# First attention core: queries and keys of the second sequence loaded in quarters of four heads instead of whole

## The chip, the cores and the metric

The kernel runs on one core of a Trainium2 chip. The metric is the device time of one execution in microseconds; lower is better. A profiled execution also has a span, from its first recorded instruction to its last, and the times of all rows below count from the start of that span.

## The reference

Four sequences of 512 tokens pass through an embedding and two layers. Each layer is an attention with 16 heads of 16 dimensions followed by a feed-forward block (a mixture of 8 experts in the first layer, dense layers with weights of plus or minus one in the second). The change is in the attention of the first layer, which is causal:

```python
q = split_heads(x @ Wq + bq)
k = split_heads(x @ Wk + bk)
v = split_heads(x @ Wv + bv)
att = jnp.einsum('bhtd,bhsd->bhts', q, k) * (1.0 / math.sqrt(Dh))
att = jnp.where(causal[None, None], att, -jnp.inf)
att = jax.nn.softmax(att, axis=-1)
o = jnp.einsum('bhts,bhsd->bhtd', att, v)
```

The result is projected, normalised and added to the residual.

## The kernel before

The program is a row of stages with a barrier between them. The stage that matters here is `causal_attention_stage`, which runs from about 170 us to 345 us. The stage ahead of it computes queries and keys, splits each into three bf16 parts, and writes them to a DRAM scratch (`Stacks.store`, L683). From there they are read back as stacks of 96 rows (`attn_q`, `attn_k` in the rows, `q[b % 2]` and `k[b % 2]` in the code): two buffers, one for even and one for odd sequences. One stack of one sequence is 1536 KB, one quarter of it (four heads) 384 KB.

The core works through 16 groups: sequence `b = 0..3` times four quads `g` of heads. For a group TensorE first multiplies queries by keys with queries on the partitions (L844, `score`), only to find each row's largest logit; VectorE reduces these scores to minima (L975). The minima are transposed (L854, `turn_minima`), ScalarE and VectorE split them into two bf16 rows (L935, L981), and SyncE writes these rows with two small DMAs (L794, `shift_rows`) into rows 96 and 97 of the query stack. Then TensorE multiplies again with keys on the partitions (L866, `score_by_key`), this time with all 98 rows, so that the maximum is already subtracted; ScalarE takes the exponential (L926), GpSimd masks the diagonal (L821), and TensorE mixes the values (L878). L844 runs seven steps ahead of L866, where a group has four steps. The four engines each have a program order written out by hand, and L866 of a group's first step waits for the two shift DMAs of that group.

SyncE issues all DMAs of this stage, in one program order and on one DMA queue: the shift rows of group 0, both stacks of sequence 1 (`stacks.load`, L687), and then for each group of sequence 0 the store of a quarter of sequence 3 (three DMAs, L683, 768 KB), the shift rows of the next group, and the quarter of sequence 2 that takes the place of the quarter just used (`stacks.load_quad`, L692), the last behind a wait for that group's L866. Groups of sequence 1 do the same with the quarters of sequence 3, without a store. The stacks of sequence 0 are loaded in the stage ahead.

Of the kernel before, what the change touches and what calls it, by code (L numbers as in the profile page):

```python
# [55 lines left out]
class Stage:  # L56
# [18 lines left out]
    def count(self, n):  # L75

        return n + 1 if self.from_one else n
# [583 lines left out]
class Stacks:  # L661
# [37 lines left out]
        pe.wait_ge(self.arrived[b % 2], 16 * self.LOADS * (b // 2 + 1))  # L699

    def wait_quad(self, engine, b, g):
        if b < 2:
            engine.wait_ge(self.arrived[b], 16 * self.LOADS)
        else:
            engine.wait_ge(self.quad_arrived[g], 16 * self.LOADS * (b - 1))


def causal_attention_stage(nc, name, ident, neg_causal, stacks, v_rows, output):
# [4 lines left out]
    QUAD = HEADS // 4  # L713
# [13 lines left out]
    with st:  # L727
# [19 lines left out]
        def place(step):  # L747

            return step // (TPS * QUAD), step // TPS % QUAD
# [36 lines left out]
        with nc.Block() as block:  # L786
            @block.sync
            def _(sp):
                def shift_rows(group):
                    b, g = place(TPS * group)  # L790
                    sp.wait_ge(shift_lo, count(group + 1))
                    for r in range(Stacks.SHIFT):
                        row = q[b % 2][STACK + r:STACK + r + 1, 4 * g:4 * g + 4].rearrange("r j (i t) -> r (j i) t", t=P)
                        sp.dma_start(row, shift[:, group % 2, r]).then_inc(shift_in[group % 2], 16)  # L794

                output.load(sp)
                shift_rows(0)
                stacks.wait_stored(sp, 1)
                stacks.load(sp, 1)
                for group in range(GROUPS):  # L800
                    b, g = place(TPS * group)
                    if b == 0:
                        stacks.store(sp, SEQS - 1, g)
                    if group + 1 < GROUPS:
                        shift_rows(group + 1)
                    if b + 2 < SEQS:
                        sp.wait_ge(keyed, count(KEY_FILLS * (group + 1)))
                        if g == 0:
                            stacks.wait_stored(sp, b + 2)
                        if b:  # L810
                            stacks.wait_quad(sp, b + 1, g)
                        stacks.load_quad(sp, b + 2, g)

            @block.gpsimd
# [1416 lines left out]
```

## Time and profile before

| | |
|---|---|
| time, median of 3 runs | 1279.87 us (1278.29 to 1283.42) |
| time of the profiled execution | 1276.98 us |
| its span | 1275.2 us |
| TensorE matmul busy | 1004.6 us (79%) |
| VectorE busy | 672.2 us (53%) |
| ScalarE busy | 599.8 us (47%) |
| mean granted TensorE clock | 0.932 |

The profiled execution's time is 1.8 us more than its span, and 2.9 us less than the median of the three runs. Busy shares are means over stages that differ; the change touches 170 us to 345 us only.

### The profile page before, as it was taken

To read this page: it belongs to the slowest core of one execution; us is meant where nothing else is said; L and a number is where in the kernel's file an instruction comes from. 1 tells how busy PE (TensorE), PEld (TensorE's weight loads), DVE (VectorE), ACT (ScalarE), POOL (GpSimd) and SP (SyncE) were. 2 spreads that over 40 slices of the span, in tenths; PEclk is the share of its full clock that TensorE was granted. 3 is DMA by queue.
4 is the path that set the end of the run, shared out by engine and by line. 5 is a ranking of instruction groups with operands and counts; after the bars stand their busy time and mean duration, and the time that the engine had idled before them with its cause. 6 is when DMAs were issued, how large, how long until landed. Compare 5 with 4: busy or idle time off the path is not lost. (4 is left out here: it accounts for less than half of the span.)

```text
span 1275.2 us, 24442 instructions
## 1 busy us (share of the span) xinstructions
PE 1004.6 (79%) x8166; PEld 739.5 (58%) x8167; DVE 672.2 (53%) x1917; ACT 599.8 (47%) x1207; POOL 234.5 (18%) x409
## 2 busy tenths in 40 slices
PE   0004856989774299999999748699999999699998
PEld 0003712333363299999999637477777777254554
DVE  2449575777275511111111086799999994733431
ACT  3334334666622043233332243699999994422221
POOL 5003014534431122222222120020000000200000
PEclk9999958999985599999999969799999999799999
DMA  8991956410091265555555239814040002000000
GB/s 306 427 404 36 307 140 169 117 52 2 3 321 42 83 223 172 195 172 180 187 170 196 94 121 293 238 52 101 3 101 2 2 3 59 1 17 0 16 17 17
DMA packets 79854, 160.74 MB, mean 126 GB/s; under 512 B 18956, under 2 KB 59476, under 8 KB 76436
## 3 DMA queue, kind: packets, MB, share of 16 engines
q1 hardware_dynamic: 75252, 147.27, 35.7%
q0 software_dynamic: 4512, 12.33, 3.0%
q8 instruction: 50, 0.82, 0.3%
q14 instruction: 40, 0.33, 0.1%
HBM read 124.90 MB, written 34.47 MB: 125 GB/s over the span
## 5 line engine op out<-in xcount | busy, mean ns | idle before, releaser
L1887 ACT ACTIVATE experts_h_t<-experts_ps_h,b1c 128x128 f32<-128x128 f32 x312 | 89.2, 368 | 223.2 <-PE experts_ps_h L1839 223.2
L1140 ACT ACTIVATE attn_core_prob<-attn_core_neg,attn_core_row_min 128x512 f32<-128x512 f32 x256 | 173.9, 718 | 3.7 <-DVE attn_core_row_min L1184 3.6
L1184 DVE CUSTOM_DVE_ANT_0 attn_core_neg<-attn_core_ps_s,neg_rel 128x512 f32<-128x512 f32 x256 | 168.9, 682 | 12.4 <-PE attn_core_ps_s L1084 10.6
L1093 PE MATMUL attn_core_ps_t<-ident,attn_core_prob 128*128 128x128 f32 x1024 | 159.7, 279 | 0.6 <-ACT attn_core_prob L1140 0.4
L1839 PEld LDWEIGHTS experts_ps_h<-experts_x_t,feed_w_of 128*128 128x128 f32 x1248 | 146.2, 193 | 2.5 <-issue 0.6
L1839 PE MATMUL experts_ps_h<-experts_x_t,feed_w_of 128*128 128x128 f32 x1248 | 146.5, 276 | 0.3 <-DVE experts_x_t L1908 0.3
L1850 PE MATMUL experts_ps_y<-w_all,experts_h_t 128*128 x624 | 141.0, 379 | 0.0
L1093 PEld LDWEIGHTS attn_core_ps_t<-ident,attn_core_prob 128*128 128x128 f32 x1024 | 118.8, 142 | 36.0 <-ACT attn_core_prob L1140 25.1
L975 DVE CUSTOM_DVE_ANT_0 attn_core_junk<-attn_core_ps_s,neg_causal 128x384 bf16<-128x384 f32 (+3 forms) x256 | 109.1, 484 | 45.3 <-PE attn_core_ps_s L844 45.0
L1850 PEld LDWEIGHTS experts_ps_y<-w_all,experts_h_t 128*128 128x128 f32 x624 | 115.6, 190 | 14.1
L926 ACT ACTIVATE attn_core_prob_t<-attn_core_ps_t 128x512 f32<-128x512 f32 (+1 forms) x176 | 90.1, 556 | 61.9 <-PE attn_core_ps_t L866 61.3
L1084 PE MATMUL attn_core_ps_s<-attn_k,attn_q 96*128 96x512 bf16 x256 | 98.9, 388 | 13.9 <-PEq L440 13.9
L2001 PE MATMUL signs_ps_layer<-signs_ga_hi,signs_wb 128*128 128x512 f16 x256 | 97.0, 379 | 0.0
L2001 PE MATMUL signs_ps_layer<-signs_ga_lo,signs_wb 128*128 128x512 f16 x256 | 97.0, 379 | 0.0
L1193 DVE COPY attn_core_prob_t<-attn_core_ps_t 128x512 f32<-128x512 f32 x128 | 87.8, 686 | 1.3 <-PE attn_core_ps_t L1093 1.3
L1908 DVE COPY experts_x_t<-experts_ps_x 128x256 f32<-128x256 f32 x39 | 16.5, 425 | 134.0 <-PE experts_ps_x L1827 134.0
L821 POOL TENSOR_SCALAR_AFFINE_SELECT attn_core_prob_t<-attn_core_prob_t 128x128 f32<-128x128 f32 (+2 forms) x176 | 60.1, 344 | 141.1 <-ACT attn_core_prob_t L926 138.0
L844 PE MATMUL attn_core_ps_s<-attn_k,attn_q 96*128 96x384 bf16 (+3 forms) x256 | 73.5, 326 | 14.6 <-DVE attn_core_mins L990 12.6
L1915 DVE TENSOR_TENSOR experts_y<-experts_ps_y,b2r 128x256 f32<-128x256 f32 x39 | 16.6, 425 | 123.8 <-PE experts_ps_y L1850 123.8
L232 PE MATMUL embed_ps_pmean<-embed_total,embed_ones 128*128 128x1 f32 x2 | 0.6, 348 | 99.9 <-DVE embed_total L214 99.9
L1148 ACT ACTIVATE attn_core_prob_t<-attn_core_ps_t 128x512 f32<-128x512 f32 x128 | 75.7, 591 | 7.5 <-PE attn_core_ps_t L1093 7.3
L1811 POOL DMA_INDIRECT y_rows<-experts_y,scatter_row x39 | 38.5, 988 | 200.0 <-DVE experts_y L1915 200.0
(241 smaller groups left out, 1599.2 us busy)
## 6 DMA issues: line engine op xcount, KB each, us to landing
feed_w_of<-in_L_ffn_w SPq DMA_DIRECT2D x39, 1024.0 KB, 4.8
embed_ring<-in_L_tok_weight SPq DMA_DIRECT2D x16, 2000.0 KB, 15.1
qk_scratch<-attn_qk_parts SPq DMA_DIRECT2D x32, 384.0 KB, 5.0
attn_q<-qk_scratch SPq DMA_DIRECT2D x6, 1536.0 KB, 9.4
attn_k<-qk_scratch SPq DMA_DIRECT2D x6, 1536.0 KB, 15.4
qk_scratch<-attn_qk_parts SPq DMA_DIRECT2D x32, 256.0 KB, 4.5
w_all<-in_L_ffn_w SPq DMA_DIRECT2D x8, 1024.0 KB, 11.9
qk_scratch<-attn_qk_parts SPq DMA_DIRECT2D x32, 128.0 KB, 4.7
```

The lines of the kernel that those rows point to most:

```text
L926: nc.scalar.activation(prob_t[:, step % RING, heads[0]:heads[-1] + 1, 0:width], ps_t[fill % BANKS][:, 0:len(heads) * width].rearrange("p ( ...
L975: nc.vector.tensor_tensor_reduce(junk[:, n % JUNK, 0:width], scores_of(step, j), neg_causal[:, SEQ - width:], 1.0, BIG, ALU.add, ALU.min, ...
L1084: nc.tensor.matmul(ps_s[n % BANKS][:, 0:width[i]], q[b % 2][:, h, i * P:(i + 1) * P], k[b % 2][:, h, 0:width[i]], start=True, stop=True).t ...
L1093: last = nc.tensor.transpose(ps_t[n % BANKS][:, kt * P:(kt + 1) * P], prob[:, slot, kt * P:(kt + 1) * P], ident[:])
L1140: nc.scalar.activation(prob[:, slot, 0:width[i]], neg[:, slot, 0:width[i]], ACT.Exp, bias=row_min[:, slot:slot + 1], scale=-1.0).then_inc( ...
L1148: nc.scalar.activation(prob_t[:, n // 4 % 2, n % 4, 0:width[i]], ps_t[n % BANKS][:, 0:width[i]], ACT.Copy).then_inc(act_copied, 1)
L1184: nc.vector.tensor_tensor_reduce(neg[:, slot, 0:width[i]], ps_s[n % BANKS][:, 0:width[i]], neg_bias[:, lo:lo + width[i]], 1.0, BIG, ALU.ad ...
L1193: nc.vector.tensor_copy(prob_t[:, n // 4 % 2, n % 4, 0:width[i]], ps_t[n % BANKS][:, 0:width[i]]).then_inc(dve_copied, 1)
L1839: last = nc.tensor.matmul(ps_h[s][half][:, m, :], w1_of[:, s, c, at:at + P], x_t[:, s, c, :], start=c == 0, stop=c == DC - 1)
L1850: last = nc.tensor.matmul(ps_y[s][:], h_t[:, s, m, :], w2[:, bass.ds(e, 1), m, :].rearrange("p a n -> p (a n)"), start=m == 0, stop=m == H ...
L1887: last = nc.scalar.activation(h_t[:, s, m, :], ps_h[s][m // PER_BANK][:, m % PER_BANK, :], ACT.Relu, bias=b1c[:, bass.ds(e * HC + m, 1)])
L2001: last = nc.tensor.matmul(ps[m % 4][:], w[:, k, m * P:(m + 1) * P], src[x][:, k, :], start=k == 0 and x == 0, stop=k == chunks - 1 and x == 1)
```

## The change

Sequence 1's stacks are no longer loaded by two DMAs of 1536 KB ahead of the loop. Quarter 0 is loaded there, and quarters 1, 2 and 3 in the iterations of groups 0, 1 and 2, each right behind the shift rows of the next group: eight DMAs of 384 KB. They signal on the semaphores of the quarters, so the counts of all later quarter waits move up by one round, and SyncE now also waits in the groups of sequence 0 for the quarter of sequence 1 before it issues that of sequence 2.

```diff
     def wait_quad(self, engine, b, g):
-        if b < 2:
-            engine.wait_ge(self.arrived[b], 16 * self.LOADS)
+        if b == 0:
+            engine.wait_ge(self.arrived[0], 16 * self.LOADS)
         else:
-            engine.wait_ge(self.quad_arrived[g], 16 * self.LOADS * (b - 1))
+            engine.wait_ge(self.quad_arrived[g], 16 * self.LOADS * b)
...
                 output.load(sp)
                 shift_rows(0)
                 stacks.wait_stored(sp, 1)
-                stacks.load(sp, 1)
+                stacks.load_quad(sp, 1, 0)
                 for group in range(GROUPS):
                     b, g = place(TPS * group)
                     if b == 0:
                         stacks.store(sp, SEQS - 1, g)
                     if group + 1 < GROUPS:
                         shift_rows(group + 1)
+                    if group + 1 < QUAD:
+                        stacks.load_quad(sp, 1, group + 1)
                     if b + 2 < SEQS:
                         sp.wait_ge(keyed, count(KEY_FILLS * (group + 1)))
                         if g == 0:
                             stacks.wait_stored(sp, b + 2)
-                        if b:
-                            stacks.wait_quad(sp, b + 1, g)
+                        stacks.wait_quad(sp, b + 1, g)
                         stacks.load_quad(sp, b + 2, g)
```

Only SyncE's list of DMAs changes; no other engine gets or loses an instruction. Here is SyncE's order before, from the shift rows of group 0 to those of group 2 (`q0`, `k0` hold even sequences, `q1`, `k1` odd ones; 96x8192 is a whole stack, 96x2048 a quarter).

```order
L794 DMA attn0_q0<-attn0_core_shift 1x16x128 x2
L687 DMA attn0_q1<-qk_scratch0 96x8192
L687 DMA attn0_k1<-qk_scratch0 96x8192
L683 DMA qk_scratch0<-attn0_qk_parts 128x3x512
L683 DMA qk_scratch0<-attn0_qk_parts 128x2x512
L683 DMA qk_scratch0<-attn0_qk_parts 128x512
L794 DMA attn0_q0<-attn0_core_shift 1x16x128 x2
L692 DMA attn0_q0<-qk_scratch0 96x2048
L692 DMA attn0_k0<-qk_scratch0 96x2048
L683 DMA qk_scratch0<-attn0_qk_parts 128x3x512
L683 DMA qk_scratch0<-attn0_qk_parts 128x2x512
L683 DMA qk_scratch0<-attn0_qk_parts 128x512
```

And SyncE's order of the changed kernel in the same place, up to the store of group 1.

```order
L794 DMA attn0_q0<-attn0_core_shift 1x16x128 x2
L692 DMA attn0_q1<-qk_scratch0 96x2048
L692 DMA attn0_k1<-qk_scratch0 96x2048
L683 DMA qk_scratch0<-attn0_qk_parts 128x3x512
L683 DMA qk_scratch0<-attn0_qk_parts 128x2x512
L683 DMA qk_scratch0<-attn0_qk_parts 128x512
L794 DMA attn0_q0<-attn0_core_shift 1x16x128 x2
L692 DMA attn0_q1<-qk_scratch0 96x2048
L692 DMA attn0_k1<-qk_scratch0 96x2048
L692 DMA attn0_q0<-qk_scratch0 96x2048
L692 DMA attn0_k0<-qk_scratch0 96x2048
L683 DMA qk_scratch0<-attn0_qk_parts 128x3x512
```

Ahead of the shift rows of group 1 (the second L794) there were two whole stacks and a store, 3840 KB; now there are two quarters and the store, 1536 KB. Behind them, up to the shift rows of group 2, there were two quarters and a store, 1536 KB; now there are four quarters and a store, 2304 KB. The pieces behind the shift rows of groups 2 and 3 have changed in the same way as that one.

## Rows read from the trace of the kernel before

**Rows 1.** The page: busy tenths in 40 slices of 31.9 us, the clock, DMA.

```profile
PE   0004856989774299999999748699999999699998
...
PEclk9999958999985599999999969799999999799999
DMA  8991956410091265555555239814040002000000
```

**Rows 2.** TensorE's waits, 178 to 345 us: line <- releaser: us in total, times, longest.

```profile
PE attn_core_ps_o L878 <- ACT attn_core_o_rows L941: 12.1, 15, 1.2
PE attn_core_ps_t L866 <- DMA attn_q<-attn_core_shift: 11.1, 5, 8.4
```

**Rows 3.** Timeline, TensorE: start us, us, line, op, xcount, [idle before <- releaser].

```profile
183.25 0.61 PE L866 MATMUL attn_core_ps_t<-attn_q,attn_k 98*128 98x512 bf16 x1 [1.98 <-DMA attn_q<-attn_core_shift]
...
191.53 0.50 PE L844 MATMUL attn_core_ps_s<-attn_k,attn_q 96*128 96x128 bf16 x3
...
200.40 0.61 PE L866 MATMUL attn_core_ps_t<-attn_q,attn_k 98*128 98x512 bf16 x1 [8.37 <-DMA attn_q<-attn_core_shift]
...
211.82 0.39 PE L866 MATMUL attn_core_ps_t<-attn_q,attn_k 98*128 98x512 bf16 x1 [0.27 <-DMA attn_q<-attn_core_shift]
...
220.91 0.38 PE L866 MATMUL attn_core_ps_t<-attn_q,attn_k 98*128 98x512 bf16 x1
...
230.42 0.38 PE L866 MATMUL attn_core_ps_t<-attn_q,attn_k 98*128 98x512 bf16 x1
```

**Rows 4.** Timeline, SyncE's DMA issues: start us, us of issuing.

```profile
180.82 1.23 SPq L794 DMA_DIRECT2D attn_q<-attn_core_shift  x2
182.23 0.45 SPq L687 DMA_DIRECT2D attn_q<-qk_scratch  x1
182.72 0.43 SPq L687 DMA_DIRECT2D attn_k<-qk_scratch  x1
183.19 1.79 SPq L683 DMA_DIRECT2D qk_scratch<-attn_qk_parts  x3
190.10 1.15 SPq L794 DMA_DIRECT2D attn_q<-attn_core_shift  x2
191.42 0.45 SPq L692 DMA_DIRECT2D attn_q<-qk_scratch  x1
...
208.29 1.15 SPq L794 DMA_DIRECT2D attn_q<-attn_core_shift  x2
210.31 0.40 SPq L692 DMA_DIRECT2D attn_q<-qk_scratch  x1
```

**Rows 5.** DMAs issued 190 to 191.3 us: KB each, us to landing.

```profile
attn_q<-attn_core_shift SPq DMA_DIRECT2D x2, 4.0 KB, 9.7
```

**Rows 6.** DMAs issued 211 to 214.5 us: KB each, us to landing.

```profile
qk_scratch<-attn_qk_parts SPq DMA_DIRECT2D x1, 256.0 KB, 6.4
```

**Rows 7.** DMAs issued 241 to 249.5 us: KB each, us to landing.

```profile
attn_q<-qk_scratch SPq DMA_DIRECT2D x1, 384.0 KB, 4.4
attn_k<-qk_scratch SPq DMA_DIRECT2D x1, 384.0 KB, 5.0
attn_q<-attn_core_shift SPq DMA_DIRECT2D x2, 4.0 KB, 1.7
```

**Rows 8.** Windows: busy us of each engine, granted clock, DMA share, GB/s.

```profile
182.00:204.50 22.50, 12.88 (x65) 4.85 (x66) 9.89 (x44) 7.71 (x15) 6.96 (x17) 0.65 0.94 245
...
210.00:219.50 9.50, 8.47 (x72) 3.63 (x70) 7.08 (x34) 6.24 (x15) 6.39 (x15) 1.00 0.65 167
...
248.30:257.80 9.50, 8.60 (x71) 3.54 (x69) 7.06 (x35) 6.46 (x15) 5.92 (x15) 1.00 0.34 85
```

**Rows 9.** Windows, the same columns: the clock around the stall.

```profile
183.00:187.00 4.00, 3.75 (x10) 1.49 (x11) 2.21 (x7) 2.33 (x4) 0.88 (x3) 0.50 1.08 262
187.00:191.00 4.00, 4.00 (x34) 2.11 (x36) 3.31 (x16) 3.09 (x9) 3.12 (x8) 0.92 0.97 221
191.00:195.00 4.00, 1.04 (x11) 0.17 (x3) 1.95 (x14) 0.49 (x2) 2.38 (x4) 0.93 1.00 229
195.00:200.00 5.00, 0.00 (x0) 0.00 (x0) 0.00 (x0) 0.00 (x0) 0.00 (x0) 0.50 0.98 294
200.00:204.00 4.00, 3.60 (x14) 0.91 (x15) 1.14 (x3) 1.32 (x3) 0.58 (x2) 0.50 0.97 295
```

**Rows 10.** Timeline, VectorE's last reduction before the stall, and its shift rows.

```profile
192.82 0.69 DVE L975 CUSTOM_DVE_ANT_0 attn_core_junk<-attn_core_ps_s,neg_causal 128x512 bf16<-128x512 f32 x1
...
217.52 0.27 DVE L981 SCALAR_TENSOR_TENSOR attn_core_shift<-attn_core_ps_back,attn_core_shift 16x128 bf16<-16x128 f32 x1
227.02 0.27 DVE L981 SCALAR_TENSOR_TENSOR attn_core_shift<-attn_core_ps_back,attn_core_shift 16x128 bf16<-16x128 f32 x1
```

## The prediction

> **What bounds the kernel now.** I began with the page's slices [rows 1]. The sixth and seventh slice (159 to 223 us) hold the start of the first attention core. TensorE is busy for 5 and 6 tenths there and for 8 or 9 in the slices behind, the clock stands at 5 and 8 tenths against 9, and the DMA share is at 5 and 6, more than later in the stage. The page's chain of work that ended last covers only the last stage, so it says nothing about this one, and I went to TensorE's waits in it [rows 2]. The exponential's matmul L866 waited 11.1 us for the shift rows, 8.4 us of them in one piece. The reader is to see one stall, not a steady cost; the larger sum beside it, 12.1 us in 15 pieces, belongs to the pattern of every group and is not touched.
>
> TensorE's timeline shows where [rows 3]. Its last work before the stall starts at 191.53 and lasts 0.50, so it stops at 192.03; group 1's first L866 starts at 200.40. VectorE ran its work out at 193.5 [rows 10] and had nothing either. SyncE's timeline gives the cause [rows 4]: the shift rows of group 1 were issued at 190.10, but landed only 9.7 us later [rows 5], against 1.7 us on an empty queue [rows 7]. Ahead of them, from 182.23 on, stand two stacks of 1536 KB and a store of 768 KB. The DMA engines were busy to 0.94 over 22.5 us [rows 8]. So TensorE waited for 8 KB that stood behind 3.75 MB.
>
> **What the change removes.** Ahead of group 1's shift rows there are now 1536 KB (a pair of quarters and a store), first issued at 182.23 as before. The same load stands in the queue before, behind group 2's shift rows. Its first DMA is issued at 210.31 [rows 4] and its busy share over 9.5 us is 0.65 [rows 8], that is 6.2 us of work; the store's second DMA is issued near 212.2 and lands 6.4 us after that [rows 6], at 218.6 at the latest. So last landing is about first issue + work + 1.7 us. Here: 182.23 + 6.2 + 1.7 = 190.1, the very moment at which the shift rows are issued. They should meet an almost empty queue. Group 0, whose rows had one, went from issue to L866 in 183.25 - 180.82 = 2.43 us; group 2, whose rows went over a queue just run empty, in 211.82 - 208.29 = 3.53 us [rows 3, 4]. So group 1 starts between 192.5 and 193.6; I take 192.6, as with group 0. Gain **7.8 us** (200.40 - 192.6), bounds 6.8 and, if nothing waits at all, 8.4.
>
> **What it gives besides.** In the stall the clock fell. It was at 0.93 in the mean of 191 to 195, and at 0.50 (the level of 1.2 GHz) from 195 through 204, also for the first 3.6 us of TensorE's work after the stall [rows 9]. Group 1 to group 2 took 211.82 - 200.40 = 11.42 us, the later groups 220.91 - 211.82 = 9.09 and 230.42 - 220.91 = 9.51 [rows 3]. With a gap of half a microsecond and the clock already up since before 191 [rows 9], group 1 should take 9.5. Gain **1.9 us**; bounds 0 (the clock falls all the same) and 2.3. The 9.09 came after a wait, which let the other engines get ahead; after this change I count 9.5 for groups 2 and 3 too, which gives back **0.4 us**. Without any new wait group 4 would thus start at 192.6 + 3 x 9.5 = 221.1 instead of 230.42.
>
> **What it moves.** The 2304 KB taken away from the front come back, 768 KB each behind the shift rows of groups 1, 2 and 3. Each set is then four quarters and a store, 2304 KB. Its work T: 6.2 us for quarters and store, plus a pair of quarters, 0.34 x 9.5 = 3.2 us [rows 8], is 9.4 us. By the crowded stretch, 0.94 x 22.5 = 21.2 us for 5376 KB, it is 9.1 us. That is nearly a whole group of 9.5 us, so the queue hardly runs empty before the next shift rows are issued (3.1 us ahead of their use in the steady groups: VectorE's L981 at 227.02, plus 0.3 to the issue, L866 at 230.42 [rows 3, 10]). The rows leave the queue behind the set: the first set begins at 191.42, so the rows of group 4, behind three sets, land no earlier than 191.4 + 1.7 + 3T, and with 0.1 us to the start group 4 begins at 193.2 + 3T. With T = 9.4 that is 221.4, **0.3 us** later than TensorE would like it. Taken singly, group 2 would begin at 202.6, group 3 at 212.0, group 4 at 221.4. The upper bound of T counts the added pair by its whole lone landing, 0.4 us between the issues and 5.0 us [rows 7], that is 6.2 + 5.4 = 11.6 us; group 4 would begin at 228.0 and the gain be 2.4 us. I take 9.4, since two independent windows give 9.1 and 9.4.
>
> A rule of the Trainium skill speaks against this change: "DMA: Bandwidth & Descriptors", section "Anatomy of one DMA", puts every DMA at about 2.0 us plus its bytes at 436 GB/s, and asks for large ones in its section "Bandwidth". By it a quarter costs 2.9 us, the added pair 5.8 if nothing overlaps, T would be 12.0 and the gain (230.4 - 229.2) only 1.2 us, an estimate from that page. The rows see the quarters of one pair land 4.4 and 5.0 us after issues 0.4 us apart [rows 7], so the fixed part overlaps.
>
> **Other costs at nothing.** Six more DMAs take SyncE about 0.45 us each to issue [rows 4]; a whole set with the shift rows is about 1.15 + 4 x 0.45 + 1.8 = 4.8 us of issuing in a group of 9.5. The new wait for a quarter of sequence 1 has behind it on SyncE a load, the store and the next shift rows; the quarter waited for is the first thing in its set, issued a group earlier, and lands about 5 us after the set's start. TensorE wants quarter 1 of sequence 1 for the scores of group 5, seven steps or 1.75 groups ahead of group 5's L866, near 214 us; it lands near 196. The later ones have the same 18 us to spare. If this cover were gone, scores would stop, and VectorE next.
>
> **Sum.** 7.8 + 1.9 - 0.4 - 0.3 = 9.0 us. The profiled execution becomes 1276.98 - 9.0 = 1268.0, with the span at 1266.2. The median of the runs shown is 2.9 us above the profiled execution; on it, 1279.87 - 9.0 = 1270.9, which I forecast. Everything after the core is chained by barriers and moves ahead as it is.
>
> **The rivals.**
> A, the forecast: stall gone, queue just keeps up, gain 7.5 to 9.5 us. 0.66.
> B, the stall is spread instead of removed: T is 9.9 to 11.6 us and the DMA queue sets the pace of groups 1 to 3, each microsecond of T costing three. For it: the work of a set fills the group already. Against: the steady windows. With T = 10.6 group 4 begins at 225.0, gain 5.4 us, 1274.5. 0.18, a third of it still above 6.4 us of gain.
> C, the clock falls anyway, or barriers met at other moments cost it elsewhere: group 1 again takes 11.4 us, gain about 7.1, 1272.8. Against it: TensorE is busy in 0.9 of the time here with the clock at full in every steady window [rows 8]. 0.08.
> D, the small DMAs' latencies add up one after the other: the added pair costs 2 x 4.4 us, T = 15.0, group 4 begins at 238.2 and the kernel is 7.8 us slower, 1287.7. It decides from T = 12.4 on, where 193.2 + 3T passes 230.4. Against: the overlap in [rows 7]. 0.04.
> E, the change doesn't do what it says, since the store and not the stacks holds the rows back: group 1 starts near 199, gain 1.4, 1278.5. The store is a fifth of what stood ahead. 0.04.
>
> **Numbers.** About 0.5%, 6.4 us, is what a measurement of this kernel can tell from no change. Faster: A but for 0.02, a third of B, most of C: 0.77. Slower: D, 0.04. The same: 0.19. The range goes from 1266.5 (the profiled base less 9, and the spread of runs) to 1276 (B with T of 11.1).
>
> **What would show it.** Group 1's first L866 at 192.5 to 193.6 and its shift rows landing in under 3.5 us; the clock at 1.00 from 190 through 220; first L866 of groups 2, 3 and 4 near 202.6, 212.0 and 221.4, each waiting under 0.7 us for its shift rows; DMA share near 0.95 from 191 to 220; the stage after it as long as before. Shift rows of groups 2 to 4 landing in over 4.5 us with waits of a microsecond each would make B right and me wrong.

## The result, and the profile after

The changed kernel took 1273.66 us in the median of six runs (1270.63 to 1276.51), against 1278.46 us for the kernel before (1277.65 to 1283.42): 4.8 us less, ratio 0.9958 with a 95% interval of 0.9941 to 0.9975. Timed once more, beside the next three experiments, it had 1272.39 us against 1279.08 us, ratio 0.9929 (0.9907 to 0.9952). The forecast was 9.0 us less. The direction and the range held; the gain came out at a half to three quarters of the size.

The profiled execution took 1276.16 us with a span of 1274.4 us, only 0.8 us below the span before. It is one of the two slowest of the six. So the reader has to look at the stage, counted from the start of group 0, which in this execution began 1.24 us later than before (184.49 against 183.25).

TensorE's waits of the changed kernel, 178 to 345 us, answer to [rows 2] (line <- releaser: us in total, times, longest):

```profile
PE attn_core_ps_o L879 <- ACT attn_core_o_rows L942: 11.7, 15, 1.2
PE attn_core_ps_t L867 <- DMA attn_q<-attn_core_shift: 4.7, 4, 2.0
```

The wait of 8.4 us is gone, and the longest left is 2.0, that of group 0, which was there before. Line numbers are one higher than before. TensorE's timeline answers to [rows 3]; it shows the first matmul with keys on the partitions of groups 0 to 3, and the last work ahead of group 2:

```profile
184.49 0.61 PE L867 MATMUL attn_core_ps_t<-attn_q,attn_k 98*128 98x512 bf16 x1 [1.98 <-DMA attn_q<-attn_core_shift]
...
194.05 0.39 PE L867 MATMUL attn_core_ps_t<-attn_q,attn_k 98*128 98x512 bf16 x1 [0.39 <-DMA attn_q<-attn_core_shift]
...
202.81 0.50 PE L845 MATMUL attn_core_ps_s<-attn_k,attn_q 96*128 96x128 bf16 x3
205.07 0.39 PE L867 MATMUL attn_core_ps_t<-attn_q,attn_k 98*128 98x512 bf16 x1 [1.76 <-DMA attn_q<-attn_core_shift]
...
218.21 0.38 PE L867 MATMUL attn_core_ps_t<-attn_q,attn_k 98*128 98x512 bf16 x1
```

Group 1 follows group 0 after 9.56 us instead of 17.15. Group 2 follows after 11.02 with a wait of 1.76, and group 3 only after 13.14 us, where before it was 9.09. Once group 2 has started, nothing waits for a DMA until group 3 starts. The windows, which answer to [rows 9], show what made it long (busy us of PE, PEld, DVE, ACT, POOL, then granted clock, DMA share, GB/s):

```profile
200.00:204.00 4.00, 3.32 (x33) 1.52 (x25) 1.55 (x12) 1.48 (x4) 2.14 (x5) 1.00 1.01 328
204.00:208.00 4.00, 2.93 (x16) 1.04 (x17) 2.56 (x10) 1.68 (x3) 1.44 (x5) 0.84 0.95 246
208.00:212.00 4.00, 4.00 (x21) 1.78 (x19) 2.70 (x10) 2.46 (x6) 1.94 (x6) 0.50 0.74 255
212.00:216.00 4.00, 3.69 (x17) 1.45 (x16) 0.97 (x5) 1.20 (x4) 1.40 (x3) 0.50 0.04 6
216.00:220.00 4.00, 4.00 (x33) 1.66 (x31) 2.48 (x16) 2.55 (x5) 2.87 (x6) 0.88 1.03 253
```

Shortly after the wait the clock fell to 0.50 (1.2 GHz) and stayed there for some 10 us: TensorE was busy nearly all the time and did 17 to 21 matmuls in 4 us, against 33 in the window in which the clock came back. Whether the wait brought the fall is asked below. SyncE's timeline answers to [rows 4]:

```profile
191.70 1.15 SPq L794 DMA_DIRECT2D attn_q<-attn_core_shift  x2
192.89 0.58 SPq L692 DMA_DIRECT2D attn_q<-qk_scratch  x1
...
194.18 0.30 SPq L692 DMA_DIRECT2D attn_q<-qk_scratch  x1
...
195.00 1.58 SPq L683 DMA_DIRECT2D qk_scratch<-attn_qk_parts  x3
200.06 1.15 SPq L794 DMA_DIRECT2D attn_q<-attn_core_shift  x2
```

Group 1's shift rows now land 1.7 us after their issue, and group 2's, issued at 200.06 and 200.61, in 3.3 and 4.4 us, the second at 205.0. The first three lines are from the DMA listings of these issues (KB each, us to landing). The fourth is the last DMA of the set of 2304 KB, the third one of the store that begins at 195.00: it was issued at 195.99 and landed at 203.6.

```profile
attn_q<-attn_core_shift SPq DMA_DIRECT2D x2, 4.0 KB, 1.7
...
attn_q<-attn_core_shift SPq DMA_DIRECT2D x1, 4.0 KB, 3.3
...
attn_q<-attn_core_shift SPq DMA_DIRECT2D x1, 4.0 KB, 4.4
...
qk_scratch<-attn_qk_parts SPq DMA_DIRECT2D x1, 128.0 KB, 7.6
```

From here on I use two lengths of the stage. The first goes from VectorE's shift rows of group 0 to those of group 4, in its timeline:

```profile
181.76 0.27 DVE L982 SCALAR_TENSOR_TENSOR attn_core_shift<-attn_core_ps_back,attn_core_shift 16x128 bf16<-16x128 f32 x1
...
224.31 0.28 DVE L982 SCALAR_TENSOR_TENSOR attn_core_shift<-attn_core_ps_back,attn_core_shift 16x128 bf16<-16x128 f32 x1
```

Before, group 4's stand in [rows 10] and group 0's were here:

```profile
180.52 0.27 DVE L981 SCALAR_TENSOR_TENSOR attn_core_shift<-attn_core_ps_back,attn_core_shift 16x128 bf16<-16x128 f32 x1
```

That is 227.02 - 180.52 = 46.50 us before, 224.31 - 181.76 = 42.55 after, so 4.0 us were gained (3.95). The second goes from group 4's shift rows to the next stage's first DMA: 345.75 - 227.02 = 118.73 before, 344.98 - 224.31 = 120.67 after, so 1.94 were lost, and the third difference is the later start, 1.24. 3.95 - 1.94 - 1.24 = 0.8, the difference of the spans. The loss at the end is again the clock, at 0.62 from 330 to 334 us; before it was at 1.00 there:

```profile
330.00:334.00 4.00, 4.00 (x28) 1.84 (x20) 0.12 (x1) 1.36 (x3) 0.99 (x3) 0.62 0.01 2
```

### The profile page after: what moved, and what is told of

The parts are those of the page before. It is cut to its first block and busy times, and to the rows that moved or that the text cites. A ratio compares the mean times of both kernels' runs of the same rounds, so it can differ in the third digit from the quotient of the medians.

```text
span 1274.4 us, 24452 instructions
## 1 busy us (share of the span) xinstructions
PE 1008.9 (79%) x8166; PEld 742.1 (58%) x8167; DVE 672.7 (53%) x1917; ACT 599.8 (47%) x1207; POOL 234.6 (18%) x409
## 5 line engine op out<-in xcount | busy, mean ns | idle before, releaser
L1094 PEld LDWEIGHTS attn_core_ps_t<-ident,attn_core_prob 128*128 128x128 f32 x1024 | 118.7, 142 | 36.0 <-ACT attn_core_prob L1141 25.2
```

The source lines that it names most:

```text
L1094: last = nc.tensor.transpose(ps_t[n % BANKS][:, kt * P:(kt + 1) * P], prob[:, slot, kt * P:(kt + 1) * P], ident[:])
```

## The experiments

**Theory 1**: the quarters take the stall away; what is missing of the 9 us is group 2's wait behind the first set of 2304 KB, and the fall of the clock that this wait brings. **Theory 2**: the clock's fall has nothing to do with the wait. **A third**: the number of DMAs, not their bytes, costs queue time. All ratios are against the kernel before on the same chip; the edits are against the changed kernel where nothing else is said, and `...` marks lines left out.

**The changed kernel again.** No edit.

> The changed kernel once more, unedited, timed beside the next three. Theory 1 (the set of 2304 KB behind group 1's shift rows makes group 2 wait 1.8 us, and that wait lets the clock fall): median 1272 to 1275 with runs between 1270 and 1277, group 2's first L867 about 11 us behind group 1's, a stretch at 0.50 within the following 15 us. Theory 2 (the clock's fall has nothing to do with the wait, it came by chance in the one profile): the same wait, but the profile here may show the clock at 1.00 throughout groups 1 to 4 and a span near 1268.

1272.39 us (1270.03 to 1274.09). The profile has a wait of 2.09 us, the stretch from group 0's to group 4's shift rows is 43.18 us, and the clock falls again, as theory 1 has it.

**No set over 1536 KB.**

```diff
-                    if b + 2 < SEQS:
-                        sp.wait_ge(keyed, count(KEY_FILLS * (group + 1)))
+                    if 0 < b < SEQS - 1:
+                        sp.wait_ge(keyed, count(KEY_FILLS * (group - QUAD + 1)))
                         if g == 0:
-                            stacks.wait_stored(sp, b + 2)
-                        stacks.wait_quad(sp, b + 1, g)
-                        stacks.load_quad(sp, b + 2, g)
+                            stacks.wait_stored(sp, b + 1)
+                        stacks.wait_quad(sp, b, g)
+                        stacks.load_quad(sp, b + 1, g)
```

> Each quarter of sequence 2 is loaded four groups later, behind the shift rows in the groups of sequence 1 (and each quarter of sequence 3 in those of sequence 2); no set between two shift rows holds more than 1536 KB. Theory 1: no wait over 0.7 us for shift rows in any group, the clock stays at 1.00 from 190 us to the last groups, group 4 starts 37.5 to 38.5 us after group 0 (43.2 in the profile of the changed kernel), and the time is 3 to 5 us below the changed kernel's, near 1269. Theory 2: only the wait of 1.8 us goes, the clock falls in some group all the same, 1 to 2 us below the changed kernel's.

1268.76 us (1265.74 to 1270.28), ratio 0.9906 (0.9884 to 0.9928): 3.6 us below the changed kernel beside it and 10.3 below the kernel before. It is the fastest version tried. Its TensorE timeline, to be laid beside that of the changed kernel:

```profile
193.73 0.39 PE L867 MATMUL attn_core_ps_t<-attn_q,attn_k 98*128 98x512 bf16 x1 [0.45 <-DMA attn_q<-attn_core_shift]
...
202.82 0.38 PE L867 MATMUL attn_core_ps_t<-attn_q,attn_k 98*128 98x512 bf16 x1
```

Group 2 starts 9.09 us after group 1 and waits for nothing. The clock stays up where it fell in the changed kernel:

```profile
204.00:208.00 4.00, 3.87 (x29) 1.42 (x25) 4.00 (x16) 3.04 (x7) 2.79 (x9) 1.00 0.87 275
208.00:212.00 4.00, 3.23 (x32) 1.55 (x31) 1.98 (x11) 2.43 (x7) 2.05 (x6) 1.00 0.12 18
```

Group 0 to group 4 takes 36.49 us, less than I expected (37.5 to 38.5), 10.0 us less than before. That is what the change could have given, in the profile, had group 2's rows come in time and the clock stayed up.

**One heavy set.** As the last, with quarter 0 of sequence 2 back in group 0's iteration (the edit is against the last kernel):

```diff
+                    if group == 0:
+                        sp.wait_ge(keyed, count(KEY_FILLS))
+                        stacks.wait_stored(sp, 2)
+                        stacks.wait_quad(sp, 1, 0)
+                        stacks.load_quad(sp, 2, 0)
-                    if 0 < b < SEQS - 1:
+                    if 0 < b < SEQS - 1 and group != QUAD:
```

> As the kernel with the late quarters, but quarter 0 of sequence 2 is back in the iteration of group 0, so that one set, the one behind group 1's shift rows, holds 2304 KB and the others 1536 KB. Theory 1: group 2 waits 1.5 to 2 us, the clock falls behind it, and the time is within 1 us of the changed kernel's: the later two heavy sets cost nothing. If instead the three heavy sets share the loss, it lies midway between the changed kernel and the one with the late quarters.

1270.36 us (1267.73 to 1276.17), ratio 0.9930 (0.9902 to 0.9958). The wait is back:

```profile
205.36 0.39 PE L872 MATMUL attn_core_ps_t<-attn_q,attn_k 98*128 98x512 bf16 x1 [1.70 <-DMA attn_q<-attn_core_shift]
```

but in this profile the clock did not fall behind it:

```profile
208.00:212.00 4.00, 3.23 (x29) 1.27 (x28) 3.33 (x15) 3.15 (x8) 3.48 (x9) 1.00 0.09 30
```

and the stretch took 38.81 us. So this missed theory 1's second half. The time lies midway between its neighbours, as I had expected it if all three heavy sets share the loss, but its interval holds the ratios of both neighbours, so it decides nothing. Further profiles stand below.

**Filling the wait.** The changed kernel with TensorE kept busy ahead of group 2, in two ways. The first:

```diff
+                    if kt == 0 and p == 0 and group == 2:
+                        pe.wait_ge(shift_lo, count(3))
+                        pe.wait_ge(o_out, count(1))
+                        for _ in range(FILLER):
+                            nc.tensor.transpose(ps_min, ident[:], ident[:])
```

> The changed kernel, with nine transposes of the identity (128 columns each, about 1.5 us together) put on TensorE just ahead of group 2's first L867, where it waits for the shift rows; all DMAs stand as in the changed kernel. Theory 1: TensorE's idle time there shrinks from 1.8 to about 0.3 us, group 2 starts as late as before the filling, but the clock stays at 1.00 through group 2, group 3 starts 9.1 to 9.5 us after group 2 instead of 13.1, and the time is 2 to 4 us below the changed kernel's. Theory 2: no difference, or some tenths slower.

1272.59 us (1271.3 to 1274.32), ratio 0.9936 (0.9914 to 0.9958). The filling is nine transposes. The added wait held it up for 1.18 us, and group 2 started 11.45 us after group 1, later than without it (11.02). Still the clock did not fall, and group 3 came 9.1 us after group 2; the stretch took 39.46 us. The second filling, ten transposes, writes into the score bank about to be overwritten, behind the wait that this bank needs anyway, which moves up for it:

```diff
+                    if fill >= BANKS:
+                        pe.wait_ge(exped, count(fill - BANKS + 1))
+                    if kt == 0 and p == 0 and group == 2:
+                        for _ in range(FILLER):
+                            nc.tensor.transpose(ps_t[fill % BANKS][:, 0:P], ident[:], ident[:])
                     if kt == 0 and p == 0:
                         pe.wait_ge(shift_in[group % 2], count(16 * Stacks.SHIFT * (group // 2 + 1)))
-                    if fill >= BANKS:
-                        pe.wait_ge(exped, count(fill - BANKS + 1))
```

> As the first filling, but with ten transposes of the identity that go into the score bank which group 2's first L867 is about to overwrite, so that they need no wait of their own (the first filling stood idle for 1.2 us before it could begin). Theory 1 (idle time of TensorE behind group 1 lets the clock fall): idle there under 0.4 us, group 2 starts no later than in the changed kernel, no stretch at 0.50 in groups 2 and 3, group 4's shift rows made 38.5 to 39.5 us after group 0's (42.6 and 43.2 in the two profiles of the changed kernel). Theory 2: the clock falls all the same and that stretch stays near 42.6 us.

1271.40 us (1269.72 to 1273.34), ratio 0.9944 (0.9924 to 0.9963).

```profile
204.67 0.39 PE L871 MATMUL attn_core_ps_t<-attn_q,attn_k 98*128 98x512 bf16 x1 [0.25 <-DMA attn_q<-attn_core_shift]
...
223.78 0.38 PE L871 MATMUL attn_core_ps_t<-attn_q,attn_k 98*128 98x512 bf16 x1 [0.35 <-DMA attn_q<-attn_core_shift]
```

```profile
204.00:208.00 4.00, 3.75 (x31) 1.32 (x29) 3.08 (x12) 2.45 (x6) 1.82 (x6) 1.00 0.91 219
208.00:212.00 4.00, 3.23 (x32) 1.67 (x25) 2.64 (x13) 2.45 (x7) 2.97 (x8) 1.00 0.83 294
```

The first two rows are the starts of groups 2 and 4 in TensorE's timeline, the other two are windows behind group 2's start. The DMAs are those of the changed kernel, the idle time is 0.25 us, the clock is at 1.00 and the stretch takes 38.14 us, 4 to 5 less than in three of the changed kernel's four profiles. Group 4 waits 0.35 us and comes 10.0 us after group 3, where the late quarters have 9.5: with the clock up, the later heavy sets cost about half a microsecond.

Yet the ratios of both fillings, 0.9936 and 0.9944, lie between the changed kernel's own two, 0.9929 and 0.9958: the expected 2 to 4 us did not show in time. The mean granted clock of the runs tells as little: it is 0.934 and 0.935 in the changed kernel's two sets of six, 0.935 in each filling's, and 0.936 with the late quarters. What the profiles of this stage show is thus not confirmed by the medians, over runs that spread by 3 to 6 us for the changed kernel and the fillings.

**Four more profiles**, one execution each: two of the changed kernel, two of the kernel with one heavy set, none edited further.

> The changed kernel, unedited, one more profile. What is asked: does the clock always fall behind group 2's wait? In both profiles so far it fell (waits 1.76 and 2.09 us; 42.6 and 43.2 us from group 0's to group 4's shift rows). If the wait alone decides, it falls again, with 42 us or more. If the moment decides too, some profiles show the clock at 1.00 through groups 2 and 3 and that stretch near 39 us.

> The changed kernel, unedited, a fourth profile; the same question and the same two outcomes: 42 us or more with a fall, near 39 us without.

> The kernel with one heavy set, unedited, a second profile. In its first the wait was 1.70 us, as in the changed kernel, but the clock did not fall (38.8 us from group 0's to group 4's shift rows), while two of its six runs were 5 us and more above the others. If the moment decides, the fall shows in some profiles of this kernel too, with 42 us or more; if something else in the changed kernel (the second and third heavy set) makes the clock fall, it never does, and the stretch stays near 38.8 us.

> The kernel with one heavy set, a third profile; the same question: near 38.8 us without a fall, 42 us or more with one.

With the earlier profiles:

| kernel | group 2's wait, us | clock in groups 2 and 3 | group 0 to 4, us | time of that execution |
|---|---|---|---|---|
| changed, first | 1.76 | falls, long | 42.55 | 1276.16 |
| changed, second | 2.09 | falls, long | 43.18 | 1274.09 |
| changed, third | 1.68 | falls, long | 42.36 | 1274.73 |
| changed, fourth | 2.02 | falls, short | 39.77 | 1269.57 |
| one heavy set, first | 1.70 | stays | 38.81 | 1269.70 |
| one heavy set, second | 1.70 | falls, long | 42.38 | 1275.55 |
| one heavy set, third | 2.51 | falls, short | 40.27 | 1270.66 |
| filled / filled at once | 1.18 / 0.25 (idle) | stays | 39.46 / 38.14 | 1273.88 / 1269.72 |
| two quarters first (below) | 1.16 | stays | 38.62 | 1269.98 |
| late quarters | none | stays | 36.49 | 1265.74 |

The same wait of 1.70 us was followed once by no fall and once by one of some 10 us. This is the long one, in the second profile with one heavy set, to be laid beside the rows of the first:

```profile
205.07 0.39 PE L872 MATMUL attn_core_ps_t<-attn_q,attn_k 98*128 98x512 bf16 x1 [1.70 <-DMA attn_q<-attn_core_shift]
```

```profile
208.00:212.00 4.00, 4.00 (x21) 1.80 (x20) 2.74 (x10) 2.36 (x5) 2.04 (x6) 0.50 0.07 25
```

A short fall looks like this, in the changed kernel's fourth profile:

```profile
204.00:208.00 4.00, 2.81 (x14) 0.85 (x15) 1.74 (x8) 1.09 (x2) 1.16 (x3) 0.74 0.92 223
208.00:212.00 4.00, 3.52 (x23) 1.58 (x21) 3.42 (x13) 3.28 (x7) 2.35 (x8) 0.83 0.81 277
```

After waits of 1.7 us and more the clock fell in six of seven profiles, after less in none of four. So the wait alone does not decide, and what else does is not shown. Between the two profiles with the same wait of 1.70 us the long fall costs 42.38 - 38.81 = 3.6 us over the whole stretch; from group 2 to group 3 alone it is 13.13 against 9.09 us, 4.0 us. The second and third heavy set are not needed for it, as the second profile of the kernel with one shows.

**Bytes or number of DMAs.** All eight quarters up front, in place of the two whole stacks, nothing behind the shift rows but what was there before:

```diff
-                stacks.load_quad(sp, 1, 0)
+                for g in range(QUAD):
+                    stacks.load_quad(sp, 1, g)
...
-                    if group + 1 < QUAD:
-                        stacks.load_quad(sp, 1, group + 1)
```

> All eight quarter DMAs of sequence 1 stand where the two whole stacks stood in the kernel before, ahead of the loop; nothing stands behind the shift rows but what stood there before. Theory bytes: only the bytes ahead count, group 1 waits 8.4 us as in the kernel before (7.5 to 9), and the time is that of before within 1 us. Theory fixed cost (each DMA adds about 2 us to the queue): six more DMAs lengthen the wait to 15 us or more, and the kernel is 6 to 12 us slower than before.

1279.19 us against 1279.46 us, ratio 0.9999 (0.9983 to 1.0014), in ten runs.

```profile
201.59 0.61 PE L866 MATMUL attn_core_ps_t<-attn_q,attn_k 98*128 98x512 bf16 x1 [7.46 <-DMA attn_q<-attn_core_shift]
```

Group 1 waits 7.5 us, its rows land in 8.7. Six more DMAs cost nothing that can be measured, and splitting alone gives nothing. My forecast had weighed the Trainium skill's fit of about 2.0 us and the bytes at 436 GB/s for each DMA ("DMA: Bandwidth & Descriptors", section "Anatomy of one DMA"), which the page gives for DMAs issued by GpSimd. As a sum over DMAs queued by SyncE it does not agree with this trace: the six would have added 12 us, an estimate from that fit.

**Order without quarters.** The kernel before with its two whole loads moved (the edit is against the kernel before):

```diff
-                stacks.wait_stored(sp, 1)
-                stacks.load(sp, 1)
                 for group in range(GROUPS):
...
                         shift_rows(group + 1)
+                    if group == 0:
+                        stacks.wait_stored(sp, 1)
+                        stacks.load(sp, 1)
```

> The two whole stacks of sequence 1 are loaded as in the kernel before, by two DMAs of 1536 KB, but issued right behind the shift rows of group 1. Order alone, without quarters. Theory bytes: group 1 starts 9.5 us after group 0, but behind its shift rows stand 3072 + 768 + 768 = 4608 KB, 18 to 19 us of work, so group 2 waits 9 to 11 us and the kernel is 0 to 3 us slower than before. If quarters were no part of what the change gives, it would be as fast as the changed kernel.

1283.54 us, ratio 1.0038 (1.0022 to 1.0055), slower than before by 4.1 us, a little more than I expected.

```profile
213.63 0.61 PE L867 MATMUL attn_core_ps_t<-attn_q,attn_k 98*128 98x512 bf16 x1 [11.30 <-DMA attn_q<-attn_core_shift]
```

The stall follows the bytes to group 2, which waits 11.3 us. Order alone loses, size alone gives nothing; only both together gain.

**Two quarters first.** Quarters 0 and 1 ahead of the loop, the others one group earlier than in the changed kernel's order:

```diff
                 stacks.load_quad(sp, 1, 0)
+                stacks.load_quad(sp, 1, 1)
...
-                    if group + 1 < QUAD:
-                        stacks.load_quad(sp, 1, group + 1)
+                    if group + 2 < QUAD:
+                        stacks.load_quad(sp, 1, group + 2)
```

> Quarters 0 and 1 of sequence 1 ahead of the loop, quarter 2 behind the shift rows of group 1, quarter 3 behind those of group 2. Theory bytes: 2304 KB stand ahead of group 1's shift rows, 9.4 us of work from 183.5 on, so group 1 waits 2 to 3.5 us; behind the shift rows of group 1 again 2304 KB; group 2 waits about 1 us; the last set is 1536 KB. Time between the changed kernel and before, about 2 us above the changed kernel's.

1271.14 us (1268.96 to 1274.38), ratio 0.9942 (0.9923 to 0.9960). Group 1's wait was 0.38 us, not 2 to 3.5. The set's first DMA was issued at 183.01 and its last landed at 193.25; group 1's rows, issued at 191.95 and 192.50, landed in 1.7 us as on an empty queue, and TensorE, slow at half clock in group 0, wanted group 1 only near 193.9. The set of 2304 KB costs nothing there, where the next rows were issued 8.9 us after it began. The one behind it costs 1.16 us, where they were issued after 7.2 us. The time was expected about 2 us above the changed kernel's; the ratio of 0.9942 lies between the changed kernel's two, so that missed too.

## Why the prediction was right, and where its size was off

**What the change removes: held.** Forecast 7.8 us, bounds 6.8 and 8.4; group 1 came 17.15 - 9.56 = 7.6 us earlier after group 0, its rows landing in 1.7 us. The cause (bytes ahead of the rows in one queue) is shown by both experiments that keep the bytes in place or move them whole.

**What it moves: the size of T held, the wait was mis-sized.** I took T, the work of a set of 2304 KB, as 9.4 us, and let the rows land together with the end of the set. The set's first DMA was issued at 192.89 and its last landed at 203.57; by my formula T = 203.57 - 192.89 - 1.7 = 9.0 us (9.6, 9.0 and 9.0 in the other three profiles). But the second of group 2's rows landed only at 205.03, 1.5 us behind the set (1.2 to 1.7 in the other three). Before, the rows of group 1 had landed within half a microsecond of theirs, at 200.35 against 199.86. So the term that failed is the rows' own time behind a full queue, which I put at nothing. Why they fall behind the set is not shown. The next set's quarters, issued from 201.24 on, were being moved before the rows landed:

```profile
192.90:205.00 12.10, 9.25 (x77) 3.83 (x72) 8.83 (x46) 6.47 (x15) 8.60 (x19) 1.00 0.88 252
```

252 GB/s over 12.1 us are 3.05 MB, where the set holds 2.36. And TensorE wanted group 2 after 9.09 us, as the late quarters show, not 9.5. By my sum the rows would have landed at 192.89 + 9.4 + 1.7 = 204.0, 1.0 us earlier than they did; this and the 0.4 turned a wait that I put at 0.3 to 0.7 into 1.7 to 2.1.

**What it gives besides, the clock: failed as a step.** I counted 1.9 us for a clock that stays up. It stayed up through group 1, as forecast, but then fell in group 2, in all four profiles of the changed kernel, long in three. Group 1 to 2 took 11.02 against 11.42, so of the forecast 1.4 us (1.9 less the start of the new waits, 11.42 - 10.0) came 0.4; group 2 to 3 took 13.14 us where I had 9.4. From group to group the forecast was 7.8 + 1.4 - 0.3 + 0.1 = 9.0 us (its starts at 192.6, 202.6, 212.0 and 221.4 against [rows 3]); the profile has 7.6 + 0.4 - 4.05 + 0 = 3.95. My rival C had a fall of the clock, but in group 1 and at 0.08, and rival B later rows through a longer T, without a fall. What happened lies between them: rows that came later than the set, and, as far as eleven profiles show, the clock through that wait. I priced each alone, and did not ask whether a new wait would bring the clock down. That the measured time fell inside my range is therefore in part luck: the range reached down to a gain of 4 us for the sake of a T of 11.1, and T was 9.0.

Of the signs that I had named, group 1's held: it started 9.56 us after group 0 (forecast 9.35), its rows landed in 1.7 us, and groups 3 and 4 waited for no rows. Group 2's wait, the starts of groups 3 and 4, the clock at 1.00 through 220, the DMA share (0.71 over 191 to 220, not 0.95) and, in this profile, the unchanged length of the rest of the stage missed. The sign of rival B did not come either: the rows of groups 3 and 4 landed in 1.7 us.

**Other costs at nothing: held.** In the profile of the changed kernel no score matmul waited for a DMA between 178 and 345 us; the six DMAs cost no time. **Rivals D and E** are excluded, D by the eight quarters up front, E by the shift rows of group 1.

**What stays open.** In seven of the fourteen profiles taken here the clock also falls near the stage's end (between 328 and 339 us), which makes the stretch behind group 4's shift rows 120.3 to 120.7 us instead of 118.7 to 119.2. It appears with and without the change (eight quarters up front have it, the kernel before has not), so the 1.94 us in the profile shown first are not counted as the change's. Whether the change makes it more frequent was not tested. And how much of the median's missing 4 us is the clock is not settled: the late quarters gain 3.6 us over the changed kernel, where the stretch in the profiles says 5.5 (41.97 in the mean of four, against 36.49), and the fillings, which keep the clock up in their profiles, win nothing clear of the noise in the median.

## What to carry to other kernels

When a few KB decide when TensorE goes on, sum the bytes that stand ahead of them in the same queue at the moment of their issue, and keep it below what the queue moves between the first of them and the issue of the small ones. Here the rows of group 2 were issued 7.2 us after their set began: 2304 KB was too much for that and 1536 KB was free, while 2304 KB with 8.9 us was free too. Splitting the load gave nothing without moving it, and moving it without splitting lost 4 us. A wait of 1.7 us was followed by a fall of the clock that cost another 4.0 us in one profile, and by none in another, so price a new small wait with the clock's fall, and take several profiles before the size of one is believed.

## What was not expected of the hardware

- After nearly the same wait of TensorE (1.68 to 2.09 us) the clock fell to 0.50 for about 10 us, for a third of that, or not at all. The changed kernel, unedited, ran 1269.57 to 1276.51 us.
- A DMA of 4 KB behind 2304 KB landed up to 1.7 us after the last of them (4.3 to 4.8 us after its own issue), while later quarters were already being moved. Behind 3840 KB it was 0.5 us.
- With much in the queue SyncE's own issuing grew longer: the two shift rows behind 4608 KB (the whole stacks moved back) took 3.75 us to issue instead of 1.15.
